# Moving the normalisation of the gated queries from VectorE to ScalarE in a transformer layer

## The edit

The row scale of the gated queries, one DVE product over 128x1024 elements with the reciprocal broadcast along each row, becomes eight ACT instructions over 128x128 elements each, with the reciprocal as a per-partition scale. The place of the step in the list is the same. ACT now waits for POOL's gate product and DVE's reciprocal there, and PE's transposes of the gated queries wait for ACT's semaphore instead of DVE's.

```diff
-        ... "Q_NORM": {"q_dve": 1},
+        ... "Q_NORM": {"q_act": 1},
@@ tensor
                 if name == "QG_TURN":
-                    wait("q_dve")
+                    wait("q_act")
                     transposes(q_soft, step[1], bank, full)
@@ scalar
+                if name == "Q_NORM":
+                    wait("q_pool")
+                    wait("q_dve")
+                    for i in range(NT):
+                        last = act.activation(q_soft[:, i, :], q_soft[:, i, :], ACT.Identity, scale=q_rec[:, i:i + 1])
+                    last.then_inc(sems["q_act"], 1)
@@ vector
-                if name == "Q_NORM":
-                    wait("q_pool")
-                    wait("q_dve")
-                    dve.tensor_tensor(q_soft[:, :, :], q_soft[:, :, :], bcast(q_rec), ALU.mult).then_inc(sems["q_dve"], 1)
```

More of the change, by code:

```diff
@@ L224, in counts @@
         "Q_ROPE": {"q_dve": 1, "q_pool": 2}, "Q_ROPE_SUM": {"q_dve": 2},
-        "Q_MAX": {"q_dve": 1}, "Q_EXP": {"q_act": 1}, "Q_GATE": {"q_dve": 1, "q_pool": 1}, "Q_NORM": {"q_dve": 1},
+        "Q_MAX": {"q_dve": 1}, "Q_EXP": {"q_act": 1}, "Q_GATE": {"q_dve": 1, "q_pool": 1}, "Q_NORM": {"q_act": 1},
     }[name]
```

## The computation

```python
qs = softmax(q, axis=-1)            # 16 heads, 1024 rows x 128, batch 2
ks = softmax(k, axis=-1)            # 4 groups of keys
gl = log_sigmoid(k) / 16
S  = S * exp(g_t)[..., None] + k_t[..., None] * v_t[..., None, :]
o_gla = einsum('bhk,bhkv->bhv', q_t, S)      # scanned over the rows
o = 0.5 * softmax_attention + 0.5 * o_gla
```

## Baseline

| | |
|---|---|
| time, median of three (lowest to highest) | 1388.66 us (1388.3 to 1390.11) |
| the profiled execution: time, span | 1388.68 us, 1386.7 us |
| PE busy over the span | 1318.5 us (95%) |
| DVE busy | 847.4 us (61%) |
| ACT busy | 791.0 us (57%) |
| POOL busy | 758.8 us (55%) |
| PE busy in the window 73 to 200 us | 123.90 of 127 us |
| PE, DVE, ACT busy in the window 400 to 600 us | 196.69, 135.87, 127.10 of 200 us |
| PE, DVE, ACT busy in the window 600 to 800 us | 197.93, 137.60, 131.78 of 200 us |

### One profiled run, no edit

The page is one execution under the profiler, slowest core; times in us unless marked ns, Lnnn a source line. Parts: engine busy times, 40 slices in busy tenths (PEclk is TensorE's granted clock), DMA queues, the critical chain, the costliest instruction groups (busy, mean ns, idle before and its releaser), DMA issues. The chain is left out here.

```text
span 1386.7 us, 22413 instructions
## 1 busy us (share of the span) xinstructions
PE 1318.5 (95%) x8020; PEld 1094.6 (79%) x8020; DVE 847.4 (61%) x1873; ACT 791.0 (57%) x1966; POOL 758.8 (55%) x532
## 2 busy tenths in 40 slices
PE   6599999999999999999999999999999789999997
PEld 5478888878887888788878887888778568888886
DVE  2667676676767665867576667666766454533233
ACT  4367566665756675657666756676565355423232
POOL 0566556655765575746565656665585325524242
PEclk9799999999999999999999999999999989999999
DMA  5000001000000100000001000000002010000000
GB/s 172 14 16 17 8 1 46 17 8 1 17 16 9 39 24 1 9 16 17 1 9 46 17 9 1 9 1 9 1 9 107 9 48 1 16 1 16 0 16 16
DMA packets 22957, 27.35 MB, mean 20 GB/s; under 512 B 3504, under 2 KB 20144, under 8 KB 22464
## 3 DMA queue, kind: packets, MB, share of 16 engines
q1 hardware_dynamic: 22848, 25.93, 5.8%
HBM read 23.83 MB, written 2.10 MB: 19 GB/s over the span
## 5 line engine op out<-in xcount | busy, mean ns | idle before, releaser
L851 POOL TENSOR_TENSOR probs<-probs,row_rec 128x128 f32<-128x128 f32 (+7 forms) x256 | 330.2, 1301 | 250.7 <-DVE row_rec L782 250.7
L571 PE MATMUL o_bank<-pt,v 128*128 128x512 f32 (+3 forms) x768 | 289.4, 489 | 0.0
L676 ACT ACTIVATE probs<-s_bank,row_negmax 128x128 f32<-128x128 f32 (+7 forms) x256 | 189.2, 739 | 100.1 <-DVE row_negmax L777 98.7
L777 DVE CUSTOM_DVE_ANT_0 s_bank<-s_bank,causal 128x128 f32<-128x128 f32 (+7 forms) x256 | 193.6, 759 | 57.0 <-PE s_bank L543 56.9
L556 PE MATMUL ring<-ident,probs 128*128 128x128 f32 x1152 | 180.8, 273 | 4.7 <-DVE pt L787 3.6
L556 PEld LDWEIGHTS ring<-ident,probs 128*128 128x128 f32 x1152 | 141.2, 141 | 54.7 <-issue 33.4
L543 PE MATMUL s_bank<-k_th,q_th 128*128 128x512 f32 (+3 forms) x384 | 162.6, 423 | 2.0 <-DVE q_tl L718 1.5
L571 PEld LDWEIGHTS o_bank<-pt,v 128*128 128x128 f32 x768 | 129.2, 190 | 40.1 <-issue 26.9
L787 DVE TENSOR_TENSOR pt<-ring,tri 128x512 f32<-128x512 f32 (+3 forms) x256 | 116.8, 480 | 37.8 <-PE ring L562 37.1
L543 PE MATMUL s_bank<-k_tl,q_th 128*128 128x512 f32 (+3 forms) x384 | 134.3, 350 | 0.0
L543 PE MATMUL s_bank<-k_th,q_tl 128*128 128x512 f32 (+3 forms) x384 | 134.0, 349 | 0.0
(11 more groups left out here) (193 smaller groups left out, 3310.1 us busy)
## 6 DMA issues: line engine op xcount, KB each, us to landing
k_room<-_attn_hidden_states_dram SPq DMA_DIRECT2D x8, 512.0 KB, 4.5
wq_raw<-in_L_attn_Wq_dram SPq DMA_DIRECT2D x8, 512.0 KB, 3.8
wo_raw<-in_L_attn_Wo_dram SPq DMA_DIRECT2D x16, 256.0 KB, 2.7
xs<-_attn_hidden_states_dram SPq DMA_DIRECT2D x1, 2048.0 KB, 11.0
q_room<-in_up_dram SPq DMA_DIRECT2D x1, 1792.0 KB, 7.0
k_room<-in_up_dram SPq DMA_DIRECT2D x1, 1792.0 KB, 11.8
down_raw<-in_down_dram SPq DMA_DIRECT2D x1, 1792.0 KB, 7.3
out_dram<-z SPq DMA_DIRECT2D x3, 512.0 KB, 2.9
```

What stands on the lines that cost most here:

```text
L571: pe.matmul(o_bank[:, a:], v_sb[g][:, j, :], pt[:, n % RING, a:], start=(n == 0), stop=False, skip_group_check=True).then_inc(sems["pv"], 1)
L676: act.activation(probs[i][:, :], s_bank[t % 2][:, 0:(i + 1) * P], ACT.Exp, scale=-1.0, bias=neg_max[:, i:i + 1], accum_out=row_sum[:, i:i ...
L777: dve.tensor_tensor_reduce(scores, scores, causal[:, T - (i + 1) * P:], -1.0, 3e38, ALU.add, ALU.min, neg_max[:, i:i + 1]).then_inc(sems[" ...
L851: pool.tensor_tensor(probs[i][:, :], probs[i][:, :], row_rec[:, i:i + 1].to_broadcast([P, (i + 1) * P]), ALU.mult).then_inc(sems["norm"], 1)
```

## Expected

The prediction took PE to bound the kernel, with little of DVE's or ACT's changed work on the path. Its sum was 1388.7 - 2 (DVE's relief) + 3 (ACT's lateness) = about 1390 us, 8 times in 10 between 1384 and 1399 us.

## Timing with the edit

New time over old: 1.0229, so slower.

The changed kernel takes 1420.55 us (1419.55 to 1423.73, four runs) against 1389.22 us for the kernel before beside it: a ratio of 1.0229, with a 95% interval of 1.0211 to 1.0248, that is 31 us slower. The profile is of a run of 1420.05 us.

What follows compares the result with a forecast made beforehand.

Steps and rivals of the forecast that it cites:

- what bounds, and that busy time is not the point: From 73 to 1000 us PE is busy all but about 14 us; banks or probability tiles coming free in time count.
- 8 x 0.29 = 2.3 us: ACT's eight instructions for each product, successors starting 0.29 us apart: 2.3 us a block, 74 us in all.
- the term of 0.1 us a block for ACT's lateness: Delay of the copies behind ACT's blocks, mostly not felt by PE: 0.1 us a block, 3 us in all.
- the tightest: Slot (1, 1), where ACT had only 0.92 us idle before the next copy of probabilities.
- some 2.5 us on: Slot (1, 1): PE wants the late copy's bank only after two transposes of the gated queries and one product.
- the forecast lateness of 1.4 us: Slot (1, 1): ACT's next copy of probabilities comes about 1.4 us late, most of it not felt by PE.
- saved by DVE's relief: DVE sheds 32 products, 43 us; 1 to 3 us saved of 4.9 us of PE's waits for diagonal tiles.
- The other side: ACT's blocks meet full banks, 0.5 us lost at each of 32, nothing gained: about 1403 us; slower by over 0.2%: 0.33.

## Review

### Why the prediction was wrong

It forecast no change that matters, 1390 us within 1384 to 1399; the kernel took 1420.55 us.

**The main cause.** The eight instructions hold ACT for 2.44 us at a stretch, and at three of the four places of the step list where such a block stands, what ACT then delivers comes too late for PE. (A slot is the stretch of the list for one head of a group and one half of its rows, named by these two numbers.) With the same eight instructions on ACT as spare work that nobody reads, and the product left on DVE, the kernel took 1416.65 us against 1388.22: 28 us are lost by ACT's list alone, whoever makes the scaled queries. In the changed kernel PE loses 1.44 us in each slot (3, 1), where the transposes of the gated queries wait for a PSUM bank whose copy stands behind the block, 0.82 us in nearly every slot (2, 1), where the first product waits for that copy, and 0.82 us in nearly every slot (1, 1), where the transposes wait for the scaled queries (with these made by DVE, 0.42 us for a bank, three steps on). These three hold 26.6 of the 31 us by the starts of PE's instructions; the other 5 us lie in the start and behind the fourth place, where the transposes or the next projection come 0.3 us late in most passes.

**Right: what bounds, and that busy time is not the point.** PE bounds the attention half, and the loss does not go by ACT's load: with four of the eight instructions, the other four tiles left unscaled, the kernel took 1392.49 us, a seventh of the loss for half of the work; with all eight, but the step at two other places of ACT's list, it took 1408.77 us. The block was sized well too: 8 x 0.29 = 2.3 us forecast, 2.44 us in the trace, 74 us in all forecast, 74.7 us more busy time measured.

**Wrong: the term of 0.1 us a block for ACT's lateness, 3 us in all.** It measured 31 us, a whole microsecond a block. The step failed in its premise: it took slot (1, 1) for the tightest, by the 0.92 us that ACT stood idle before one copy, and looked at no other. The slots (2, 1) and (3, 1) were not followed through. Idle time before a later copy is not the slack. The slack is the time from the end of that copy to the moment at which PE asks for it, plus the time that ACT stood idle between the block's place and the copy. In slot (3, 1) ACT ran three instructions back to back, with no idle time; its first copy of the transposed probabilities ended at 451.02 us and PE wanted the bank at 451.82, 0.8 us later. The block puts this copy back by 2.19 us, and PE loses 1.44 us; with four of the eight instructions it is put back by 1.02 us, and PE loses 0.26 us.

Even in slot (1, 1) two things were misread. The prediction had PE want the bank behind the late copy some 2.5 us on; in the trace of the kernel before, PE wants it at 515.38 us, 0.94 us after the copy ends (513.84 + 0.60), so that the forecast lateness of 1.4 us would have cost about 0.5 us, and with spare work on ACT it did cost 0.42 us. And a consumer was passed over: the argument took the transposes of the gated queries as running meanwhile, when it is these that need the block's own result. DVE had been ready 1.25 us before PE asked; ACT is late, because it comes to the step only after the copy ahead of it and takes 2.44 us instead of 1.35.

**Wrong: 2 us, or 1 to 3 us, saved by DVE's relief.** With one of the eight instructions left and seven tiles unscaled, so that DVE was relieved of all and ACT burdened by 0.4 us a head, the kernel took 1388.26 us, 0.9999 of the time before (0.9990 to 1.0009, so at most 1.4 us saved). The waits for the diagonal tiles from 73 to 1000 us are 2.6 and 2.3 us there, as they were before. The 39 us that DVE was spared were time that nobody waited for.

**The other side was named, but under-sized.** The prediction's way to a slower kernel was full banks at 0.5 us a block, 1403 us (32 x 0.5 us on 1388.7 us make 1404.7). The mechanism is part of the one seen; the size was half of it, since the blocks also delay what is read out of the copies and the block's own result.

In slot (3, 1) of the changed kernel the first copy of the transposed probabilities, whose transposes PE had issued at 461.11 us, started only at 464.14 us, after the block and the one instruction between: it did not pass them. The Trainium skill says of the queues of ScalarE, VectorE and GpSimd, in "PSUM — Partial Sum Buffer", section "Engine vs sequencer instructions", that they are "strict FIFO", and this row agrees.

### What to carry to other kernels

Before work is moved to an engine with spare time, go through each place at which it lands: what stands next behind it in that engine's list, when did that end before, and when did its reader ask for it? The new block is free up to that slack, idle time included, and costs about the rest in every pass; here 1.27 us cost 0.26 us, and 2.44 us cost 1.44. The same block put into an idle gap of ACT cost nothing in the loops in one place, and in another, ahead of an exponential, 0.78 us a pass. Work taken from an engine that nobody waits for gains nothing. Where TensorE bounds the kernel, an engine that also empties its PSUM banks is a poor one to give long stretches to, even at a busy share of 57%. Whether the eight instructions would be free if they were spread one by one over the list was not run.

### What the runs showed of the hardware that was not expected

POOL sped up when DVE gave up its product. In slot (1, 1) POOL's subtraction of 128x512 took 1.97 us while DVE's product of two SBUF operands ran beside it (511.56 and 511.04 us of the kernel before), 1.28 us in the changed kernel, and again 1.97 us with the product back on DVE and ACT as busy as in the changed kernel. The 0.69 us more are near what was left of the product when POOL began (512.39 - 511.56 = 0.83 us). It is so in all eleven slots of the kernel before in which this subtraction began during the product: seven with 0.82 us of it left took 1.97 us, four with 1.12 us left took 2.25 us. POOL's busy time fell from 758.8 to 734.3 us by the change. The Trainium skill tells of this in "SBUF — State Buffer", section "Who interferes with whom": a DVE instruction with two SBUF inputs contends with a GpSimd instruction that reads SBUF, and issue order decides which of them blocks. These rows agree, with DVE first. None of it is seen in the time: from 73 to 1000 us no wait of PE in either kernel is for POOL, and with one of the eight instructions left POOL is busy 728.0 us and the time is that of the kernel before.
